# Weighing the fourth block of a selective scan on two engines in turn, a transposed layout for a projection, a fourth weight buffer, and scan loops written out

## What was changed

In the scan, block 3 is weighed by VectorE in every second step only (even slots, but not state index 0). In the others ScalarE weighs it together with block 2 into a wider `hc`, and TensorE adds it up in PSUM, so L626 has 512 columns there. The sum of VectorE is added to the result at the end of the quarter. All loops of the scan are written out on every engine, with constants in place of registers. In the cross attention `near` is laid out with i innermost, so the copies write it with a stride and the matmuls read it in order. In the experts the weights have four buffers, rows still three.

```diff
@@ -171,9 +171,9 @@
         c_cols = sb("c_cols", [P, TOK // P, NS])
         work = [sb(f"work{i}", [P, B * PADDED]) for i in range(4)]
         b_rows = sb("b_rows", [P, B_DEEP, QUARTER])
-        hc = sb("hc", [P, HC_DEEP, 3 * DI])
+        hc = sb("hc", [P, HC_DEEP, 4 * DI])
         y_last = sb("y_last", [P, 2, DI])
-        y_t = sb("y_t", [P, 3 * DI])
+        y_t = sb("y_t", [P, 4 * DI])
         banks = ctx.enter_context(nc.psum_tensor("m_banks", [P, 8, BANK], F32))
         pairs = [banks[:, 2 * i:2 * i + 2, :].rearrange("p a n -> p (a n)") for i in range(4)]
 
@@ -199,6 +199,10 @@
         def c_col(quarter, i, j):
 
             return c_cols[:, quarter * BLOCKS + i, bass.ds(j, 1)]
+
+        def on_vector(j, slot):
+
+            return slot % 2 == 0 and not (isinstance(j, int) and j == 0)
 
         loaded = sem("loaded")
         dve_step, pool_step = sem("dve_step"), sem("pool_step")
@@ -224,15 +228,12 @@
         LOADS = [(ident, "ident"), (w_in, "m_w_in"), (ln_wb, "m_ln"), (cols_in, "m_cols"), (w_bc, "m_w_bc"),
                  (w_dt, "m_w_dt"), (a_neg, "m_a_log"), (w_out, "m_w_out")]
 
-        def steps(engine, step, quarter, deep, peel):
+        def steps(step, quarter, deep):
 
 
             n0 = quarter * NS
-            for j in range(peel):
+            for j in range(NS):
                 step(quarter, j, n0 + j, j % deep)
-            with engine.Fori(peel, NS - deep + 1, deep) as j:
-                for i in range(deep):
-                    step(quarter, j + i, j + (n0 + i), (peel + i) % deep)
 
         def before(quarter, j):
 
@@ -260,7 +261,7 @@
             for quarter in range(QUARTERS):
                 if quarter % 2 == 0:
                     sp.wait_ge(b_stored[quarter // 2], 16)
-                steps(nc.sync, fetch, quarter, B_DEEP, B_DEEP)
+                steps(fetch, quarter, B_DEEP)
 
         @block.gpsimd
         def _(pool):
@@ -289,7 +290,7 @@
                                         over_k(b_rows[:, slot, :]), ALU.mult).then_inc(bx_ready, 1)
 
             for quarter in range(QUARTERS):
-                steps(nc.gpsimd, weigh, quarter, B_DEEP, B_DEEP)
+                steps(weigh, quarter, B_DEEP)
 
         @block.scalar
         def _(act):
@@ -381,8 +382,10 @@
                 quarter, j = before(quarter, j)
                 act.wait_ge(upper_turned, n + 1)
                 after(act, summed, n - (HC_DEEP - 1))
-                nc.scalar.activation(hc[:, slot, 2 * DI:3 * DI], turned_block(2), ACT.Identity,
-                                     scale=c_col(quarter, 2, j)).then_inc(upper_weighed, 1)
+                for i in (2,) if on_vector(j, slot) else (2, 3):
+                    ins = nc.scalar.activation(hc[:, slot, i * DI:(i + 1) * DI], turned_block(i), ACT.Identity,
+                                               scale=c_col(quarter, i, j))
+                ins.then_inc(upper_weighed, 1)
                 act.wait_ge(lower_turned, n + 1)
                 for i in range(2):
                     ins = nc.scalar.activation(hc[:, slot, i * DI:(i + 1) * DI], turned_block(i), ACT.Identity,
@@ -393,7 +396,7 @@
 
                 act.wait_ge(summed, (quarter + 1) * NS)
                 after(act, y_turned, quarter)
-                nc.scalar.activation(y_t[:], banks[:, y_bank:y_bank + 2, :].rearrange("p a n -> p (a n)")[:, 0:3 * DI],
+                nc.scalar.activation(y_t[:], banks[:, y_bank:y_bank + 2, :].rearrange("p a n -> p (a n)"),
                                      ACT.Copy).then_inc(yt_copied, 1)
 
             def act_step(quarter, j, n, slot):
@@ -406,7 +409,7 @@
                 weigh_c(quarter, j - 2, n - 2, (slot - 2) % HC_DEEP)
 
             for quarter in range(QUARTERS):
-                steps(nc.scalar, act_step, quarter, HC_DEEP, 2 * HC_DEEP)
+                steps(act_step, quarter, HC_DEEP)
             for j in range(NS - 2, NS):
                 weigh_c(QUARTERS - 1, j, (QUARTERS - 1) * NS + j, j % HC_DEEP)
             copy_y(QUARTERS - 1)
@@ -491,17 +494,16 @@
 
             def add_last(quarter, j, n):
 
-                quarter, j = before(quarter, j)
                 total = y_last[:, quarter % 2, :]
                 dve.wait_ge(upper_turned, n + 1)
                 dve.wait_ge(upper_weighed, n + 1)
-                if isinstance(j, int) and j == 0:
-                    ins = nc.vector.tensor_scalar(total, turned_block(3), c_col(quarter, 3, j), None, ALU.mult)
+                if isinstance(j, int) and j == 2:
+                    nc.vector.tensor_scalar(total, turned_block(3), c_col(quarter, 3, j), None, ALU.mult)\
+                        .then_inc(last_added, 3 if quarter == 0 else 4)
                 else:
-                    dve.wait_ge(last_added, n)
-                    ins = nc.vector.scalar_tensor_tensor(out=total, in0=turned_block(3), scalar=c_col(quarter, 3, j),
-                                                         in1=total, op0=ALU.mult, op1=ALU.add)
-                ins.then_inc(last_added, 1)
+                    dve.wait_ge(last_added, n - 1)
+                    nc.vector.scalar_tensor_tensor(out=total, in0=turned_block(3), scalar=c_col(quarter, 3, j),
+                                                   in1=total, op0=ALU.mult, op1=ALU.add).then_inc(last_added, 2)
 
             def scan(n, slot):
 
@@ -536,13 +538,12 @@
                         gate_y(quarter - 1)
                     elif j == 4:
                         add_out(quarter - 1)
-                if not (isinstance(n, int) and n == 0):
+                if slot == 1 and not (isinstance(j, int) and j == 1):
                     add_last(quarter, j - 1, n - 1)
 
             dve.wait_ge(c_copied, 1)
             for quarter in range(QUARTERS):
-                steps(nc.vector, dve_step_of, quarter, 2, 6)
-            add_last(QUARTERS - 1, NS - 1, QUARTERS * NS - 1)
+                steps(dve_step_of, quarter, 2)
             gate_y(QUARTERS - 1)
             add_out(QUARTERS - 1)
 
@@ -604,13 +605,13 @@
             pe.wait_ge(scan_setup, 1)
             pe.wait_ge(c_copied, 1)
 
-            def turn_state(n, slot):
+            def turn_state(n, slot, first=False):
 
                 pe.wait_ge(scanned, n + 1)
-                for blocks, free, done in (((2, 3), (upper_weighed, last_added), upper_turned),
-                                           ((0, 1), (lower_weighed,), lower_turned)):
-                    for sem_free in free:
-                        after(pe, sem_free, n)
+                for blocks, free, done in (((2, 3), upper_weighed, upper_turned), ((0, 1), lower_weighed, lower_turned)):
+                    after(pe, free, n)
+                    if done is upper_turned and slot % 2 == 1 and not first:
+                        pe.wait_ge(last_added, n)
                     for i in blocks:
                         for k in range(CT):
                             ins = nc.tensor.transpose(turned_block(i)[:, k * P:(k + 1) * P],
@@ -623,8 +624,9 @@
                 pe.wait_ge(upper_weighed, n + 1)
                 pe.wait_ge(lower_weighed, n + 1)
                 nc.tensor.matmul(banks[:, y_bank, :], ident[:], hc[:, slot, 0:2 * DI], start=start, stop=stop)
-                nc.tensor.matmul(banks[:, y_bank + 1, 0:DI], ident[:], hc[:, slot, 2 * DI:3 * DI], start=start, stop=stop)\
-                    .then_inc(summed, 1)
+                width = 2 * DI if start or slot % 2 == 1 else DI
+                nc.tensor.matmul(banks[:, y_bank + 1, 0:width], ident[:], hc[:, slot, 2 * DI:2 * DI + width],
+                                 start=start, stop=stop).then_inc(summed, 1)
 
             def turn_y(quarter):
 
@@ -633,12 +635,14 @@
                 pe.wait_ge(diag_ready, CT)
                 for k in range(CT):
                     nc.tensor.matmul(banks[:, y_bank + k, :], skip_diag[:, k, :], u[:, k, cols], start=True, stop=False)
-                pe.wait_ge(last_added, (quarter + 1) * NS)
+                pe.wait_ge(last_added, (quarter + 1) * NS - 1)
+                for k in range(CT):
+                    nc.tensor.matmul(banks[:, y_bank + k, 3 * P:4 * P], y_last[:, quarter % 2, k * P:(k + 1) * P],
+                                     ident[:], start=False, stop=False)
                 for i in range(BLOCKS):
                     for k in range(CT):
-                        src = y_last[:, quarter % 2, k * P:(k + 1) * P] if i == 3 else \
-                            y_t[:, i * DI + k * P:i * DI + (k + 1) * P]
-                        ins = nc.tensor.matmul(banks[:, y_bank + k, i * P:(i + 1) * P], src, ident[:],
+                        ins = nc.tensor.matmul(banks[:, y_bank + k, i * P:(i + 1) * P],
+                                               y_t[:, i * DI + k * P:i * DI + (k + 1) * P], ident[:],
                                                start=False, stop=(i == BLOCKS - 1))
                 ins.then_inc(y_turned, 1)
 
@@ -662,7 +666,7 @@
                 turn_state(n0, 0)
                 if quarter > 0:
```

(41 more changed lines are left out.)

## What the kernel has to compute

```python
# block 1: selective scan, d_inner 256, d_state 64; 2048 positions (8 x 256)
def step(h, inputs):
    d_t, B_t, C_t, u_t = inputs
    dA = jnp.exp(d_t[:, :, None] * A)
    h = h * dA + (d_t * u_t)[:, :, None] * B_t[:, None, :]
    y_t = jnp.einsum('bdn,bn->bd', h, C_t)
    return (h, y_t)
_, ys = jax.lax.scan(step, h0, seq)
y = jnp.transpose(ys, (1, 0, 2)) + u * D
y = y * jax.nn.silu(z)
out = y @ W_out

# block 2: cross attention, 16 heads of 64; the part with relative positions
out = out + jnp.einsum('bhij,ijd->bihd', attn, rel_v[dist])
...
return out.reshape(b, nq, INNER) @ Wo + bo

# block 3: one shared and 7 routed experts, top 2
for e in range(E_ROUTED):
    eo = _swiglu(flat, routed_gate[e], routed_up[e], routed_down[e])
    routed = routed + combine[:, e:e + 1] * eo
```

## Baseline

| what | value |
|---|---|
| time, median of 3 | 1932.48 us (1932.01 to 1936.26) |
| profiled execution: its time, its span | 1931.8 us, 1929.9 us |
| busy: PE, DVE, ACT, POOL | 1632.5, 1357.9, 1274.0, 1094.0 us |
| instructions | 33918 |
| the 256 scans (L511) | start at 86.5 to 765.6 us, 2271 ns each (median) |
| L625, both passes of 512 columns, in a steady step | 1.02 us, L626 begins 0.86 us after it |
| L626, both passes of 256 columns, in a steady step | 0.59 us |
| L616, eight transposes, in a steady step | 1.06 us, L625 begins 0.90 us after it |
| L288 (POOL), back to back | 4.84 us for two |
| L1411, weights of an expert, DMA issue to landing | 5.4 us median |
| granted TensorE clock, 260 to 600 us, and 1309.7 to 1329.9 us | 0.99 to 1.00, and 1.00 |

### One profiled run, no edit

How to read it: one execution, slowest core, us unless ns; L and a number is a source line. 1 busy time by engine, 2 the same in 40 slices (tenths; PEclk the granted TensorE clock), 3 DMA queues, 4 the chain that set the end, 5 groups by cost and what they waited for, 6 DMA issues and landing times. The chain is left out here.

```text
span 1929.9 us, 33918 instructions
## 1 busy us (share of the span) xinstructions
PE 1632.5 (85%) x8992; PEld 1198.2 (62%) x8992; DVE 1357.9 (70%) x2384; ACT 1274.0 (66%) x3960; POOL 1094.0 (57%) x1227
## 2 busy tenths in 40 slices
PE   5699989989999999689999999998879937997824
PEld 2465565556556555478888888885568825665612
DVE  6899989999999999446666666652423354665477
ACT  4689989998998998347777777752212236776223
POOL 1289979998998997125565555651534442332024
PEclk9599999999999999899999999998989968998956
DMA  1133323332333332310000000102145424342000
GB/s 42 49 94 102 103 85 102 103 101 89 103 102 92 100 102 72 121 35 8 6 4 9 8 7 6 39 2 83 56 142 175 149 74 80 68 84 65 0 19 22
DMA packets 73756, 130.46 MB, mean 68 GB/s; under 512 B 10163, under 2 KB 32827, under 8 KB 72107
## 3 DMA queue, kind: packets, MB, share of 16 engines
q1 hardware_dynamic: 68040, 106.81, 19.1%
q0 software_dynamic: 5600, 22.30, 3.4%
HBM read 117.69 MB, written 14.29 MB: 68 GB/s over the span
## 5 line engine op out<-in xcount | busy, mean ns | idle before, releaser
L288 POOL TENSOR_TENSOR m_work<-m_du,m_b_rows 128x1024 f32<-128x1024 f32 x256 | 605.4, 2365 | 140.6 <-DVE m_work L511 69.9
L511 DVE TENSOR_TENSOR_SCAN m_work<-m_banks,m_work 128x1024 f32<-128x1024 f32 x256 | 581.7, 2273 | 3.2 <-ACT m_banks L374 2.8
L374 ACT ACTIVATE m_banks<-m_delta,m_a_neg 128x510 f32<-128x510 f32 x512 | 332.7, 683 | 32.9 <-DVE m_work L511 1.8
L616 PE MATMUL m_banks<-m_ident,m_work 128*128 128x128 f32 x2048 | 276.2, 279 | 72.0 <-DVE m_y_last L502 51.0
L616 PEld LDWEIGHTS m_banks<-m_ident,m_work 128*128 128x128 f32 x2048 | 224.4, 143 | 161.1 <-DVE m_work L511 112.0
L963 ACT ACTIVATE c_e_b<-c_banks,c_nmax 128x77 f32<-128x77 f32 (+2 forms) x768 | 243.4, 342 | 74.0 <-DVE c_nmax L1066 73.0
L625 PE MATMUL m_banks<-m_hc,m_ident 128*128 128x512 f32 x512 | 263.2, 596 | 0.4
L875 POOL TENSOR_TENSOR c_e_b<-c_e_b,c_z_inv 128x154 f32<-128x154 f32 (+2 forms) x384 | 170.2, 475 | 162.1 <-DVE c_z_inv L1075 160.2
L388 ACT ACTIVATE m_hc<-m_banks,m_c_cols 128x256 f32<-128x256 f32 x512 | 213.2, 469 | 1.0 <-PE m_banks L616 0.8
L626 PEld LDWEIGHTS m_banks<-m_hc,m_ident 128*128 128x128 f32 x512 | 97.6, 191 | 122.9 <-issue 122.9
L963 ACT ACTIVATION_READ_ACCUMULATOR c_e_b<-c_banks,c_nmax 128x1 f32 x768 | 164.6, 214 | 0.0
(11 more groups left out here) (396 smaller groups left out, 2830.9 us busy)
## 6 DMA issues: line engine op xcount, KB each, us to landing
m_b_rows<-m_b_scratch SPq DMA_DIRECT2D x256, 256.0 KB, 3.1
h_v_stack<-h_piece_scratch SPq DMA_DIRECT2D x24, 192.0 KB
h_k_stack<-h_piece_scratch SPq DMA_DIRECT2D x72, 64.0 KB
c_weights<-in_c_weights SPq DMA_DIRECT2D x1, 3072.0 KB, 12.0
h_piece_scratch<-h_pieces SPq DMA_DIRECT2D x8, 384.0 KB, 2.8
e_x_sorted<-in_e_fill SPq DMA_DIRECT2D x1, 2838.0 KB
e_rows<-e_x_sorted SPq DMA_DIRECT2D x22, 129.0 KB, 2.2
e_y_back<-e_y_pairs SPq DMA_DIRECT2D x8, 256.0 KB, 5.1
```

Of the source, the lines that this page charges most:

```text
L288: nc.gpsimd.tensor_tensor(bx[slot % 2].rearrange("p (k n) -> p k n", k=CT), du[:, :, cols], over_k(b_rows[:, slot, :]), ALU.mult).then_inc ...
L374: ins = nc.scalar.activation(time(decay[slot % 2])[:, 2 * k:2 * k + 2, 1:], time(delta[:, k, cols])[:, :, 1:], ACT.Exp, scale=a_neg[:, k, ...
L511: nc.vector.tensor_tensor_scan(state[slot], decay[slot], bx[slot], 0.0, ALU.mult, ALU.add)\
L616: ins = nc.tensor.transpose(turned_block(i)[:, k * P:(k + 1) * P], state[slot % 2][:, k * QUARTER + i * P:k * QUARTER + (i + 1) * P], iden ...
```

## Timing with the edit

Run time went down by 1.4%.

The changed kernel took 1906.65 us (median of 4, 1899.67 to 1912.32) against 1932.24 us: ratio 0.9861, 95% interval 0.9825 to 0.9898. In later runs beside each other on one chip the same change gave 28.3 us (1905.13 against 1933.38), of which 19.4 belong to the two small changes in the cross attention and the experts and about 9 to the shared weighing in the scan; writing the loops out is worth nothing that the runs can show. Single executions of the changed kernel lie up to 12.6 us apart, and the intervals of the two ratios overlap, so 25.6 and 28.3 us cannot be told apart.

What follows compares the result with a forecast made beforehand. The prediction took ScalarE as the scan's new bound, 5.09 us for two steps against 5.15. Scan -3, projection -8 and experts -14 from 1932.5 gave 1907.5 us, stated as 1908, range 1896 to 1922 us.

Steps and rivals of the forecast that it cites:

- The bound moves from VectorE to ScalarE: Steady scan: with half the adds taken from VectorE, ScalarE sets the pace, 5.09 us for two steps against 5.15.
- ScalarE's term: Scan: ScalarE needs 2.36 + 2.73 us for two steps, at most 7 us gained in 128 pairs, put at -3 us.
- ScalarE and TensorE waiting for each other: Scan: handshakes between the two engines eat some of the at most 7 us, leaving -3 us.
- Written-out loops remove register work: Scan: writing the loops out removes register work that cannot be seen at the steady pitch; no size given.
- ScalarE and TensorE holding each other up, the way to the other side: Scan's heavy steps: a pair takes 5.5 us, +45 us outweighs 22 us of gains, 1955 us; slower given 0.05.
- The projection: Cross attention: read in order, 368 columns take 0.37 us a pass, so 20 us become 12: -8 us.
- The experts: Experts: a fourth weight buffer issues loads about 6 us earlier, removing 15.5 us of waits in 14 groups: -14 us.

## Review

### Why the prediction was right in its sum, and wrong in three of its terms

The main cause of the 25.6 us is three-fold, and each part was measured. The projection with W_o, read in order, takes 10 us in place of 20. The fourth weight buffer shortens the phase of the experts' groups from 129 to 117 us. Both together, with the scan left alone, gave 19.4 us (1914.0 against 1933.4); they were not run apart, so the split between them is read from the traces. Letting ScalarE and TensorE take every second weighing of block 3 gave 8.9 us more with the loops written out (1905.1 us), 10.5 with the hardware loops kept (1903.5 us). The median of the changed kernel, 1906.65 us, was forecast as 1908, but by luck: the terms were -3, -8 and -14 where the runs show -9 to -10.5, about -10, and -9 to -12. The scan and the projection were worth more than forecast and the experts less. The measured terms add up to 28 us or more; 28.3 us is what the later runs of the same two kernels gave (1905.13 against 1933.38).

**The bound moves from VectorE to ScalarE: right.** Before, VectorE was busy 100 us of 100 in the steady scan, with 2.573 us from one scan's start to the next one's (the pitch); after, ScalarE was, with 2.491. With block 3 left out of TensorE's adding the pitch stayed at 2.49 us; with it left out of ScalarE's weighing it fell to 2.44. The busy share of TensorE, 99.86 of 100, would have pointed to the wrong engine: the profile models the ends of its matmuls, and the shares alone did not tell the two apart.

**The size of ScalarE's term: too large, so the scan's gain too small (-3 us forecast, -9 to -10.5 measured).** A light step is one in which ScalarE weighs three blocks, a heavy one four. The forecast put a light and a heavy step at 2.36 + 2.73 = 5.09 us, against 5.15 before. Measured from start to start they take 2.30 + 2.68 = 4.98 us. The largest part of the miss is the 0.75 us that the forecast gave to the last two blocks of each step, read off an engine with slack; back to back they take 0.71 to 0.72. The blocks sit at the end of ScalarE's work in a step, and there its pause hides the overlap with the next decay. Where ScalarE ran late, after a start of a quarter, and did not pause, the trace before had shown the true figure, 281.54 to 282.25 us, 0.71:

```profile
281.54 0.83 ACT L388 ACTIVATE m_hc<-m_banks,m_c_cols 128x256 f32<-128x256 f32 x2
282.25 1.30 ACT L374 ACTIVATE m_banks<-m_delta,m_a_neg 128x510 f32<-128x510 f32 x2
```

Against a margin of 0.06 us a pair, a miss of 0.11 us was larger than the term itself: 0.17 us for 128 pairs is 21 us and not 7. The forecast then took 4 of its 7 us off for ScalarE and TensorE waiting for each other; no such wait shows in the steady steps, and what was lost was lost elsewhere.
The Trainium skill, page "ScalarE: Activation LUTs", section "What ACT_TABLE_LOAD costs", says that activations back to back overlap by about 93 ns, and gives a fixed part plus 0.833 ns an element. The trace agrees nearly: it has 0.46 to 0.47 us for one block of 256 alone and 0.35 to 0.37 from start to start, an overlap of about 0.11 us.

**What the sum left out: the starts of the quarters.** Of the 21 us that the steady pitch gives, the scan stage kept 12 in the first profiled execution. The 32 scans that follow the four starts of a quarter took 109.0 us against 105.3 before, 3.8 us more, where the steady pitch would give 2.6 less, and that although one of the passages before ran at a lower clock and none after. After the last scan the stage takes 17.8 us in place of 16.4. Where the granted clock was 1.00 at a passage from one quarter to the next, eight scans took 26.5 us before and 28.1 to 28.2 in the changed kernel. With block 3 left out of TensorE's adding the one passage at that clock took 26.9, with it left out of ScalarE's weighing 28.1. So most of the 1.7 us are TensorE's additional columns: at the passages it is TensorE that counts, in the steady steps ScalarE.

**Written-out loops remove register work: it has no price here.** Put on the kernel before, they changed nothing (ratio 1.0002, 0.9985 to 1.0018); taken off the changed kernel, they changed nothing that clears the spread either (1903.5 against 1905.1 us). ScalarE as the full bound kept its 4.98 us for two steps with registers and branches. The removal of 3600 instructions moved no end.

**ScalarE and TensorE holding each other up, the way to the other side: did not come about.** From 300 to 415 us of the steady scan ScalarE waited for no transposed block, and 1955 us was far off.

**The projection: mechanism right, size off (-8 us forecast, 9.9 measured by VectorE's wait for it, 20.2 to 10.3 us).** It went from 19.2 to 9.7 us between first and last start. The forecast took 1.0 ns a column from the duration of two 512-column passes, 1.02 us, which holds more than the time until the next may start; from start to start they take 0.86 us, 0.84 ns a column, and the ordered projection runs at the same rate (0.31 us for 368 columns, against 0.62 with the stride of 256 bytes). Both figures stood in the table of the kernel before. The granted clock was 1.00 in that stretch before and after, so the clock had no part in it.
The Trainium skill, page "Advanced Engine Details and Errata", section "SBUF Cachelines", says that accesses to the same 16-byte line run at full speed, and that a new line at each access costs. The trace agrees, and puts it at a factor of two for an fp32 matmul that reads one element per line.

**The experts: mechanism right, size too large (-14 us forecast, 9.3 to 12.4 measured over the stage).** The forecast read 15.5 us of waits in 14 groups. They were 8.5 us of the weight load and 7.0 us of the matmul behind it, in the same seven groups, so one wait was counted twice. Seven other groups waited too, 2.7 us that the list names no releaser for; the count of 14 came out by luck, with 11.2 us of late weight loads in place of 15.5. The starts of the matmuls agree: the first matmul of a group follows the last transposes by 0.22 us without a wait, and the starts before were late by 10.6 us in sum. The rest of the 12 us by which the phase is shorter is about 0.07 us that each such group of matmuls takes longer after a stop, and 0.2 us of the first group. The forecast's argument for the fourth buffer, that it issues the load a group earlier, some 6 us, while a wait was at most 1.6 us long, held: no wait for weights is left.

**What stays open.** Single executions of the changed kernel lie between 1899.7 and 1912.3 us. In one pair of them 5.2 of 6.3 us lay in the scan, where TensorE's clock was granted at 0.68 for 5 us at a passage between quarters, so at the lower of its two levels, 1.2 GHz, for part of them, and at 1.00 at the same passage of the other, though its idle time before, 1.93 us, was the same. In the eight traces 9 of 24 passages ran so, the first one of the kernel before among them, and each took 1.5 to 2.2 us more than one with the clock at 1.00. What makes the clock fall in one and not in the other is not shown, nor is whether it explains the whole spread.

### What to carry to other kernels

Where the bound is to move from one engine to another, read the second engine's cost from start to start in a stretch where it is itself behind, as a pause hides the overlap of instructions and a margin of a few per cent is lost in it. Tell the bound by making each candidate's work smaller in turn, not by busy shares when two of them are near full, and tell it for each stretch by itself: the engine that sets the steady steps need not be the one that sets the passages between them. A wait that is listed for the weight load and for the matmul is one wait, and a wait listed under no releaser can still be one of the same kind; the starts settle both. Loops with registers cost nothing here, on an engine whose instructions start 0.36 us apart and more.

### What the runs showed of the hardware that was not expected

An fp32 matmul that reads its moving operand with a stride of 256 bytes runs at 1.69 ns a column and pass, in order at 0.84: a factor of two. Reading PSUM with such a stride, and writing in runs of eight elements, cost the two copying engines nothing (0.60 us on ScalarE and 0.69 on VectorE for 128x512 in both layouts). Records of activations over 510 elements grew from 0.68 to 0.94 us on average when ScalarE was saturated, with the same 0.62 us from start to start. At equal idle time before, TensorE's granted clock was 0.68 over 5 us at one passage and 1.00 at the same passage of another execution, which changed four passes of 512 columns from 1.88 to 3.39 us.
